# State space stage: segments of y a step later, reloads carried to the next pair, x loaded by ScalarE

## The chip, the cores and the metric

The kernel runs on one core of a Trainium2 chip. The metric is the device time of one execution in microseconds (us). Before the change the median of three runs is 9146.24 us (9144.89 to 9170.36).

## What is computed

A model in three parts: a state space network of three layers with averaging by two between them (750, 375 and 187 positions), one attention layer and one mixture of experts, each with a residual. Only the first part is touched. Cut to what matters:

```python
def _ssm_layer(x, A_log, Dp, W_dbc, W_dt, b_dt):
    A = -jnp.exp(A_log)
    dbc = jnp.einsum('ble,ce->blc', x, W_dbc)
    delta, Bm, Cm = jnp.split(dbc, [DT_RANK, DT_RANK + N_STATE], axis=-1)
    delta = jax.nn.softplus(jnp.einsum('blr,er->ble', delta, W_dt) + b_dt)
    dA = jnp.exp(delta[..., None] * A)
    dBx = (delta * x)[..., None] * Bm[:, :, None, :]
    _, hs = jax.lax.associative_scan(combine, (dA, dBx), axis=1)   # h = dA * h + dBx
    y = jnp.einsum('blen,bln->ble', hs, Cm)
    return y + Dp * x
for i in range(3):
    x = _ssm_layer(x, A_log[i], ...)
    if i < 2:
        x = x[:, :l // 2 * 2].reshape(b, l // 2, 2, d).mean(axis=2)
h = x
h = h + attention(layernorm(h))
h = h + experts(layernorm(h))
```

with 64 batch rows, 64 features e and 64 states n.

## The kernel before

`state_space_layers` works through 32 pairs of batch rows. The 128 partitions hold 64 states times the 2 rows of the pair. A **step** is one scan on DVE over 750 elements (748 in the last layer): one feature of layer 0, two of layer 1, four of layer 2. So a pair has 64 + 32 + 16 = 112 steps, which this document numbers 0 to 111 (layer, or stage, 1 begins at step 64, stage 2 at 96). For each step

- SP loads `b_x` (delta times x of the step's features, the same for all states) from DRAM, two steps at a time into one of four slots (L435, 750 KB). A slot is free once the scans of the two steps in it are done, and its next load is for six steps on.
- POOL multiplies it by `b_in` (L727 and L730).
- PE spreads delta over the partitions into `ps_d`, a ring of three (L821); the spread of step k waits for the scan of step k - 3.
- ACT makes the decay of it, exp in place (L597).
- DVE scans, `h <- ps_d, b_x` (L690).

`h` has two halves, each for a group of a quarter of a stage's steps. When a group's last scan is done, y is made of it in **segments** of 64 positions (`segment`, L850, four matmuls each; 12, 6 and 3 segments per group in the three stages) through one bank `ps_y`; ACT copies each pair of segments to `y_sb` (L615), SP stores it to DRAM (`store_set`, L448) and, some steps later, reloads it in another order as `y_nat` (`load_y`, L468, eight small DMAs per group in four pairs). The last group's segments of stages 0 and 1 are done two per step in the next stage. A scan that begins a group waits until the segments of the group before the last (at a stage's second group: of the whole previous stage) have left its half of h.

Beside this runs the **chain**: the operands of the next layer, or of the next pair's layer 0, in small steps in fixed order. "mean" and "mixed" (or "turn" and "turned" for the loaded x) give the layer's input; "z", "exp", "more", "log" and then "rest", "raised", "logged", "delta" form 1 - (1 + e), + e, + log(1 + e), + relu in PSUM, where e is exp(-abs(z)); "high", "u", "middle", "low" split delta in three parts; "ustore" and "stack" move them; "b" and "c" give `b_in` and `c_out`. "last" adds up the result of a pair. "keep1", "keep2" halve x on POOL. Each chain step waits for the one before by the semaphore `chain_done`.

The order on every engine comes from one list, `iteration_plan`: for each step "main", then the segments, then reloads that are due (`FETCH_LAG` steps after a group's last segment), then chain steps by `DELAY`, `AFTER` and `START`, then loads and POOL's products, which run ahead. All engines go through the same list and do what is theirs, in that order. An iteration takes stage 0 of one pair, stage 1 of the one before, stage 2 of the one before that; the chain steps that stand in an iteration belong to neighbouring pairs.

The segment of a slot is found by this line (L212), and what is still to be reloaded at the end of an iteration is put at its end (L277):

```python
q = slot - SPG[stage] - 1
...
plan += [job for _, job in to_fetch]
```

## Time and profile before

| | us |
|---|---|
| median of the runs | 9146.24 |
| the profiled execution | 9156.03 |
| its span, first to last instruction | 9154.0 |
| DVE busy | 7222.4 (79%) |
| PE busy | 6795.5 (74%) |
| POOL busy | 6174.1 (67%) |
| ACT busy | 5481.0 (60%) |

The scans of the state space stage run from about 70 us to about 7080 us; attention and experts follow. In an in-order engine the number to look for is its idle time, and which engine ended it: a row of costs ends in `busy us, mean ns | idle us <- releaser`. For DMA there is the share of the 16 DMA engines' time, for PE the clock that the throttle granted, 1.00 for 2.4 GHz and 0.50 for 1.2 GHz.

### The profile page before, as it was taken

How to read it: one execution, taken by the hardware profiler on the slowest of the kernel's cores; microseconds unless marked ns; L12 is line 12 of the kernel's file. 1: busy time of each engine (PE TensorE's matmuls, PEld its weight loads, DVE VectorE, ACT ScalarE, POOL GpSimd, SP SyncE). 2: the span in 40 equal slices, each digit the busy share in tenths (PEclk: the TensorE clock that was granted, in tenths of full speed). 3: DMA queues.
4: the chain of work that ended last, by engine and by line, in shares of the span. 5: the costliest groups of instructions: out<-in, count | busy, mean ns of one | idle time of the engine just before them, and what ended most of it. 6: DMA issues, size and time to landing. Idle time of an engine off the chain costs nothing. (4 is left out here: it accounts for less than half of the span.)

```text
span 9154.0 us, 129302 instructions
## 1 busy us (share of the span) xinstructions
PE 6795.5 (74%) x43074; PEld 2728.4 (30%) x43074; DVE 7222.4 (79%) x7063; ACT 5481.0 (60%) x11302; POOL 6174.1 (67%) x4103
## 2 busy tenths in 40 slices
PE   5777777777777777777777777777776677777888
PEld 1222222222222222222222222222222454443333
DVE  5888888888888888888888898888895555555555
ACT  4566666666666666666666666666664344443333
POOL 4788888888888888888888888888884222220000
PEclk8678777777777777777777787777775555558989
DMA  5778888878888888777788888888784333330000
GB/s 165 237 259 266 269 265 265 264 258 270 267 266 263 265 264 270 253 264 263 261 270 268 266 272 264 271 264 267 263 274 151 86 94 93 90 83 15 8 7 7
DMA packets 979162, 1937.61 MB, mean 212 GB/s; under 512 B 583752, under 2 KB 666701, under 8 KB 978589
## 3 DMA queue, kind: packets, MB, share of 16 engines
q1 hardware_dynamic: 978589, 1930.46, 65.0%
q8 instruction: 300, 4.92, 0.2%
q14 instruction: 273, 2.24, 0.1%
HBM read 1459.34 MB, written 438.45 MB: 207 GB/s over the span
## 5 line engine op out<-in xcount | busy, mean ns | idle before, releaser
L690 DVE TENSOR_TENSOR_SCAN h<-ps_d,b_x 128x750 f32<-128x750 f32 (+1 forms) x3584 | 5905.7, 1702 | 853.0 <-ACT ps_d L597 374.6
L597 ACT ACTIVATE ps_d<-ps_d,decay 128x750 f32<-128x750 f32 (+2 forms) x6144 | 3479.2, 621 | 2049.9 <-PE ps_d L821 2029.7
L727 POOL TENSOR_TENSOR b_x<-b_x,b_in 128x750 f32<-128x750 f32 x2048 | 3291.0, 1648 | 657.9 <-DMA b_x<-u_rows 482.0
L821 PE MATMUL ps_d<-stack,pick 96*128 96x238 bf16 (+6 forms) x9728 | 2175.0, 337 | 1233.3 <-DVE h L690 1161.8
L730 POOL TENSOR_TENSOR b_x<-b_x,b_in 128x750 f32<-128x750 f32 (+1 forms) x1536 | 2473.3, 1642 | 620.2 <-DMA b_x<-u_rows 619.1
L850 PE MATMUL ps_y<-h,c_out 128*32 128x256 f32 x21504 | 2050.0, 470 | 547.3 <-DVE h L690 327.6
L821 PEld LDWEIGHTS ps_d<-stack,pick 96*128 96x128 bf16 x9728 | 744.6, 105 | 2945.4 <-DVE h L690 1936.4
L615 ACT ACTIVATE y_sb<-ps_y 128x512 f32<-128x512 f32 (+1 forms) x1408 | 827.0, 587 | 224.3 <-PE ps_y L850 213.1
L850 PEld LDWEIGHTS ps_y<-h,c_out 128*32 128x32 f32 x21504 | 503.0, 121 | 1428.0 <-ACT y_sb L615 525.9
L1256 POOL TENSOR_TENSOR root<-root,power 96x2 f32<-96x2 f32 x128 | 89.3, 697 | 757.0 <-DVE root L983 757.0
L1634 POOL TENSOR_TENSOR root_ffn<-root_ffn,power_ffn 125x3 f32<-125x3 f32 x32 | 27.2, 849 | 708.6 <-DVE root_ffn L983 708.6
L1597 DVE TENSOR_TENSOR weighted<-ps_m,active 128x375 f32<-128x375 f32 x512 | 257.5, 545 | 301.9 <-ACT active L1479 300.3
L1163 ACT ACTIVATE probsT<-ps_t 96x384 f32<-96x384 f32 (+1 forms) x256 | 124.3, 486 | 413.8 <-PE ps_t L1332 413.8
L1479 ACT ACTIVATE active<-ps_h,b 128x375 f32<-128x375 f32 x512 | 261.4, 567 | 101.5 <-PE ps_h L1652 100.7
L1332 PE MATMUL ps_t<-ident_att,scores 96*96 96x96 f32 (+1 forms) x1024 | 219.7, 367 | 56.2 <-DVE scores L1232 51.6
L1659 PE MATMUL ps_m<-mix_parts,select 112*128 112x375 bf16 x512 | 158.5, 345 | 137.9 <-DVE weighted L1597 121.4
L1652 PE MATMUL ps_h<-xT_ffn,w 64*128 64x375 f32 x1024 | 252.0, 570 | 0.0
L1265 POOL TENSOR_TENSOR rel_sc<-rel_sc,nothing 96x260 f32<-96x260 f32 (+3 forms) x256 | 230.8, 929 | 13.5 <-ACT rel_sc L1145 13.4
L1689 PE MATMUL ps_o<-weighted,w 128*64 128x375 f32 x1024 | 232.8, 535 | 0.6 <-DVE weighted L1597 0.6
L1156 ACT ACTIVATE scores<-scores,top 96x187 f32<-96x187 f32 x512 | 224.8, 441 | 9.0 <-DVE top L1220 4.8
L769 PEld LDWEIGHTS ps_r<-halver,y_nat 64*128 64x128 f32 (+2 forms) x1152 | 190.6, 243 | 92.5 <-issue 61.9
L769 PE MATMUL ps_r<-halver,y_nat 64*128 64x32 f32 (+2 forms) x1152 | 213.2, 327 | 0.3
(158 smaller groups left out, 5666.7 us busy)
## 6 DMA issues: line engine op xcount, KB each, us to landing
b_x<-u_rows SPq DMA_DIRECT2D x1536, 750.0 KB, 5.7
y_scratch<-y_sb SPq DMA_DIRECT2D x384, 768.0 KB, 7.1
b_x<-u_rows SPq DMA_DIRECT2D x256, 748.0 KB, 5.9
spread<-rel_sc SPq DMA_DIRECT2D x128, 423.0 KB
y_scratch<-y_sb SPq DMA_DIRECT2D x128, 384.0 KB, 4.9
pos<-spread SPq DMA_DIRECT2D x128, 280.5 KB
stack<-part SPq DMA_DIRECT2D x96, 187.5 KB, 5.6
y_nat<-y_scratch SPq DMA_DIRECT2D x1024, 12.0 KB, 4.0
```

The lines of the kernel that those rows point to most:

```text
L597: last = act.activation(d, d, ACT.Exp, scale=decay[:, stage, e:e + 1])
L615: act.activation(to, ps_y[:, 0:256 * segs], ACT.Copy).then_inc(y_copied, 1)
L690: dve.tensor_tensor_scan(h[:, g % 2, place * wide:(place + 1) * wide], ps_d[:, d_slot(stage, s), 0:wide], b_x[:, slot, half:half + wide], ...
L727: last = pool.tensor_tensor(b_u, b_u, b_in[0][:, 0:n], ALU.mult)
L730: last = pool.tensor_tensor(b_u, b_u, b_in[stage][:, None, 0:n].to_broadcast([128, f, n]), ALU.mult)
L769: last = pe.matmul(ps_r[:, a:a + rows // 2], y_nat[kind - 1][0:rows, c, :, :].rearrange("q b e -> q (b e)"), halver[0:rows, 0:rows // 2], ...
L821: last = pe.matmul(to[:, a:b], pick[:, r, :], stack[stage][:, q, a - j * n:b - j * n], start=True, stop=True)
L850: last = pe.matmul(to.rearrange("p (l e) -> p e l", e=GE), c_out[stage][:, piece, :, :].rearrange("p b l -> p (b l)"), states, start=True, ...
L1479: act.activation(active[:, p % 2, j, :], ps_h[:, p % 2, j, 0:tokens], ACT.Relu, bias=b1[:, e:e + 1]).then_inc(hidden_active, 1)
L1597: dve.tensor_tensor(weighted[:, p % 2, j, :], ps_m[:, j, 0:tokens], active[:, p % 2, j, :], ALU.mult)\
L1652: last = pe.matmul(ps_h[:, p % 2, j, 0:tokens], w1[rows, p, :], xT[rows, place, :], start=True, stop=True)
L1689: last = pe.matmul(ps_o[j * E:(j + 1) * E, 0:tokens], w2[:, 2 * p + j, :], weighted[:, p % 2, j, :], start=p == 0 and j == 1, stop=p == pa ...
```

## The change

- Segments stand later: `SEG_LAG` gives two steps later in stage 0 and one in stages 1 and 2. Their copies, stores and reloads follow; the last two reloaded groups of a pair, and for stage 2 its group 2's last segment, fall into the next iteration.
- Reloads that are open at the end of an iteration are handed to the next one and come there one pair per step, where before all of them stood at the end.
- The chain gets a step "less": ACT makes 1 - (1 + e), in place, in `t_more`. "rest" then is one matmul with `ident`, where before it was one with `minus` and one with `ones`.
- "last" is three chain steps, one per segment of the result, where before it was one.
- The x of the next pair is loaded from ACT's queue, and stands, with "stack" and the rest of the chain before it, some four steps later.
- The chain of the second half of an iteration may begin at step 62 or when the first is through; `FOLLOWS` gives the chain that each stage's operands wait for.

```diff
--- before.py
+++ after.py
...
 FETCH_LAG = (6, 5, 3)
+SEG_LAG = (3, 2, 2)
...
         s += [("z", h), ("zout", h)]
-    s += [("exp", 0), ("more", 0), ("log", 0)]
+    s += [("exp", 0), ("more", 0), ("less", 0), ("log", 0)]
...
 CHAINS = {0: chain(0), 1: chain(1), 2: chain(2), "keep1": [("keep", 0)], "keep2": [("keep", 0)],
-          "last": [("last", 0), ("lastout", 0), ("laststore", 0), ("laststore", 1)]}
...
+          "last": [("last", c) for c in range(SEGS[2])] + [("lastout", 0), ("laststore", 0), ("laststore", 1)]}
...
+AFTER = {("low", "rest"): 3, ("low", "b"): 3, ("stack", "b"): 0, ("xload", "b"): 0, ("laststore", "laststore"): 1, ("keep", "mean"): 3, ("last", "last"): 1}
+START = (2, 62)
+FOLLOWS = ("keep2", "last", "keep1")
...
-    q = slot - SPG[stage] - 1
+    q = slot - SPG[stage] - SEG_LAG[stage]
...
 def iteration_plan(i):
+
+    return plan_and_rest(i)[0]
+
...
+@lru_cache(maxsize=None)
+def plan_and_rest(i):
...
     plan, to_fetch, todo, begin = [], [], [], 0
+    if i > 0:
+        to_fetch = [[wait, (what, stage, lag + 1, g, t)] for wait, (what, stage, lag, g, t) in plan_and_rest(i - 1)[1]]
...
         prior, lag = ((2, 1), (0, 0), (1, 0))[stage]
         spilled = has(i - lag, prior)
         if stage < 2:
-            assert not todo
-            todo, begin = list(ahead[stage]), sum(STEPS[:stage]) + START[stage]
+            todo, begin = todo + ahead[stage], max(begin, START[stage])
...
-    plan += [job for _, job in to_fetch]
+    if i == ITERATIONS:
+        plan, to_fetch = plan + [job for _, job in to_fetch], []
     plan += [("load",) + f for f in to_load + units_ahead]
     plan += [("feed",) + f for f in to_feed + ahead_of_time]
-    return plan
+    return plan, to_fetch
...
-        return chain_before(i, "keep2" if stage == 0 else "keep1")
+        return chain_before(i, FOLLOWS[stage])
...
-        def load_x(pair, b, users=0):
-
-            if due(users):
-                sp.wait_ge(chain_done, users)
-            sp.dma_start(x_nat[:, :, b, :], x[pair, b]).then_inc(x_loaded, 16)
-
-        for b in range(2):
-            load_x(0, b)
...
-                elif what[0] == "chain" and what[2][0] == "xload":
-                    if runs(i, 0):
-                        load_x(i + 1, what[2][1], chained(i, 2, ("delta", 0)))
...
-                if what == ("chain", "keep1", ("keep", 0)) and runs(i, 0) and not runs(i, 2):
-                    for b in range(2):
-                        load_x(i + 1, b, chain_before(i, "keep1"))
...
+        def load_x(pair, b, users=0):
+
+            if due(users):
+                act.wait_ge(chain_done, users)
+            act.dma_start(x_nat[:, :, b, :], x[pair, b]).then_inc(x_loaded, 16)
+
+        for b in range(2):
+            load_x(0, b)
...
             name, half = step
+            if name == "xload" and runs(i, 0):
+                load_x(i + 1, half, chained(i, 2, ("delta", 0)))
+            elif name == "keep" and kind == "keep1" and runs(i, 0) and not runs(i, 2):
+                for b in range(2):
+                    load_x(i + 1, b, chain_before(i, "keep1"))
...
             elif name == "more":
                 act.wait_ge(chain_done, previous)
                 act.activation(t_more[:, 0:n], t_decay[:, 0:n], ACT.Identity, bias=1.0).then_inc(chain_done, 1)
+            elif name == "less":
+                act.wait_ge(chain_done, previous)
+                act.activation(t_more[:, 0:n], t_more[:, 0:n], ACT.Identity, scale=-1.0, bias=1.0).then_inc(chain_done, 1)
...
         def chain_step(i, kind, step):
             name, half = step
...
-            elif name == "rest":
+            elif name in ("rest", "raised", "logged", "delta"):
                 pe.wait_ge(chain_done, chained(i, kind, step) - 1)
                 a, b = HALVES[kind][half]
-                pe.matmul(ps_r[:, 0:b - a], minus[:, :], t_more[:, a:b], start=True, stop=False)
-                pe.matmul(ps_r[:, 0:b - a], ones[:, 0:128], ones[:, 0:b - a], start=False, stop=False)\
-                  .then_inc(chain_done, 1)
-            elif name in ("raised", "logged", "delta"):
-                pe.wait_ge(chain_done, chained(i, kind, step) - 1)
-                a, b = HALVES[kind][half]
-                term = {"raised": t_decay, "logged": t_delta, "delta": t_relu}[name]
-                pe.matmul(ps_r[:, 0:b - a], ident[:, :], term[:, a:b], start=False, stop=name == "delta")\
+                term = {"rest": t_more, "raised": t_decay, "logged": t_delta, "delta": t_relu}[name]
+                pe.matmul(ps_r[:, 0:b - a], ident[:, :], term[:, a:b], start=name == "rest", stop=name == "delta")\
                   .then_inc(chain_done, 1)
...
             elif name == "last":
                 pe.wait_ge(chain_done, chained(i, kind, step) - 1)
-                for g in (GROUPS - 2, GROUPS - 1):
-                    pe.wait_ge(y_loaded[2][g % 2], load_count(i - 1, 2, g))
-                for c in range(SEGS[2]):
-                    rows = min(SEG, LENGTHS[2] - c * SEG)
-                    to = ps_r[0:rows, 128 * c:128 * c + 128]
-                    pe.matmul(to, xT[2][:, c * SEG:c * SEG + rows], skip[:, 2, :], start=True, stop=False)
-                    last = pe.matmul(to, ident[0:rows, 0:rows],
-                                     y_nat[2][0:rows, c, :, :].rearrange("q b e -> q (b e)"), start=False, stop=True)
-                last.then_inc(chain_done, 1)
+                c = half
+                if c == 0:
+                    for g in (GROUPS - 2, GROUPS - 1):
+                        pe.wait_ge(y_loaded[2][g % 2], load_count(i - 1, 2, g))
+                rows = min(SEG, LENGTHS[2] - c * SEG)
+                to = ps_r[0:rows, 128 * c:128 * c + 128]
+                pe.matmul(to, xT[2][:, c * SEG:c * SEG + rows], skip[:, 2, :], start=True, stop=False)
+                pe.matmul(to, ident[0:rows, 0:rows], y_nat[2][0:rows, c, :, :].rearrange("q b e -> q (b e)"),
+                          start=False, stop=True).then_inc(chain_done, 1)
```

How the order moves, at three places. In the rows, b_x of 1x1500 or 1x1496 is a load of two steps, y_nat of 16x3x16 a reload of stage 2, of 16x6x16 of stage 1.

SP at the end of one pair and the start of the next, before:

```order
L435 DMA b_x<-u_rows 128x1x1500
L468 DMA y_nat<-y_scratch 16x3x16 x2
L448 DMA y_scratch<-y_sb 128x768
L468 DMA y_nat<-y_scratch 16x3x16 x14
L435 DMA b_x<-u_rows 128x1x1500 x2
```

and after:

```order
L435 DMA b_x<-u_rows 128x1x1500
L468 DMA y_nat<-y_scratch 16x3x16 x4
L435 DMA b_x<-u_rows 128x1x1500
L448 DMA y_scratch<-y_sb 128x768
L468 DMA y_nat<-y_scratch 16x3x16 x4
L435 DMA b_x<-u_rows 128x1x1500
```

The block of fourteen reloads is gone; four stand between one b_x load and the next.

SP around step 56, where x is loaded (`t_delta` is the buffer that it shares), before:

```order
L448 DMA y_scratch<-y_sb 128x1536
L408 DMA stack<-part 32x4x187
L395 DMA t_delta<-in_x_dram 125x6x64
L435 DMA b_x<-u_rows 128x1x1500
L395 DMA t_delta<-in_x_dram 125x6x64
L435 DMA b_x<-u_rows 128x1x1500 x2
```

and ACT around step 59 after:

```order
L607 ACTIVATE ps_d<-ps_d,decay 128x750
L512 DMA t_delta<-in_x_dram 125x6x64
L607 ACTIVATE ps_d<-ps_d,decay 128x750
L625 ACTIVATE y_sb<-ps_y 128x512
L512 DMA t_delta<-in_x_dram 125x6x64
L607 ACTIVATE ps_d<-ps_d,decay 128x750
L585 ACTIVATE b_in<-ps_r 128x187
```

Both x loads left SP, and stand on ACT between the decays of neighbouring steps.

PE in stage 1, from step 71 to 73 before (three rows of ps_d are the spread of one step), with the first z matmul of the chain:

```order
L821 MATMUL ps_d<-stack,pick 128x375
L821 MATMUL ps_d<-stack,pick 128x137
L821 MATMUL ps_d<-stack,pick 128x238
L850 MATMUL ps_y<-h,c_out 32x16x16 x4
L776 MATMUL ps_r<-xT,w_delta 128x384
```

and from step 71 to 72 after:

```order
L852 MATMUL ps_y<-h,c_out 32x16x16 x8
L823 MATMUL ps_d<-stack,pick 128x375
L823 MATMUL ps_d<-stack,pick 128x137
L823 MATMUL ps_d<-stack,pick 128x238
L852 MATMUL ps_y<-h,c_out 32x16x16 x8
L784 MATMUL ps_r<-xT,w_delta 128x384
```

The last two segments of stage 0 (x8) now stand behind the spread of step 72, whose scan begins a group; before, they stood two steps earlier, and z stood behind the first segment of stage 1.

## Rows read from the trace of the kernel before

**Rows 1.** The page's costliest group: line, engine, operation, tiles, count | busy, mean ns | idle.

```profile
L690 DVE TENSOR_TENSOR_SCAN h<-ps_d,b_x 128x750 f32<-128x750 f32 (+1 forms) x3584 | 5905.7, 1702 | 853.0 <-ACT ps_d L597 374.6
```

**Rows 2.** Windows: length, PE, PEld, DVE, ACT, POOL busy, PEclk, DMA share, GB/s.

```profile
3018.30:3232.30 214.00, 162.98 (x1102) 59.03 (x1094) 189.08 (x128) 145.63 (x280) 181.38 (x115) 0.76 0.81 266
3137.60:3232.30 94.70, 71.11 (x570) 28.61 (x562) 82.29 (x54) 71.95 (x169) 78.17 (x50) 0.81 0.87 280
```

**Rows 3.** Timeline of DVE in that pair: start, length, instructions [idle before].

```profile
3032.67 19.43 DVE L690 TENSOR_TENSOR_SCAN h<-ps_d,b_x 128x750 f32<-128x750 f32 x12 [4.22 <-POOL b_x L727]
```

**Rows 4.** Scans by line: whole pair, then windows from 3018.3, 3050, 3080, 3120, 3142, 3171, 3203.

```profile
L690 DVE TENSOR_TENSOR_SCAN h<-ps_d,b_x 128x750 f32<-128x750 f32 (+1 forms) x112 | 184.7, 1703 | 24.8 <-ACT ps_d L597 11.1 <-POOL b_x L727 8.8 <-PE ps_y L850 1.8
...
L690 DVE TENSOR_TENSOR_SCAN h<-ps_d,b_x 128x750 f32<-128x750 f32 x7 | 11.6, 1705 | 5.8 <-POOL b_x L727 5.8
...
L690 DVE TENSOR_TENSOR_SCAN h<-ps_d,b_x 128x750 f32<-128x750 f32 x5 | 8.5, 1709 | 1.4 <-ACT ps_d L597 1.4
...
L690 DVE TENSOR_TENSOR_SCAN h<-ps_d,b_x 128x750 f32<-128x750 f32 x4 | 6.9, 1720 | 2.2 <-ACT ps_d L597 2.1
...
L690 DVE TENSOR_TENSOR_SCAN h<-ps_d,b_x 128x750 f32<-128x750 f32 x10 | 16.4, 1699 | 4.3 <-POOL b_x L727 3.0 <-issue 1.3
...
L690 DVE TENSOR_TENSOR_SCAN h<-ps_d,b_x 128x750 f32<-128x750 f32 x10 | 16.7, 1707 | 3.6 <-ACT ps_d L597 3.0 <-POOL b_x L730 0.6
...
L690 DVE TENSOR_TENSOR_SCAN h<-ps_d,b_x 128x750 f32<-128x750 f32 x4 | 6.9, 1720 | 3.7 <-ACT ps_d L597 3.2 <-POOL b_x L730 0.5
...
L690 DVE TENSOR_TENSOR_SCAN h<-ps_d,b_x 128x748 f32<-128x748 f32 x15 | 25.0, 1704 | 3.7 <-PE ps_y L850 1.8 <-ACT ps_d L597 1.3 <-POOL b_x L730 0.5
```

**Rows 5.** Timelines of SP (SPq) and of POOL at the hand-over to this pair.

```profile
3018.06 7.63 SPq L468 DMA_DIRECT2D y_nat<-y_scratch  x14
3025.74 1.17 SPq L435 DMA_DIRECT2D b_x<-u_rows  x2
...
3030.87 6.43 POOL L727 TENSOR_TENSOR b_x<-b_x,b_in 128x750 f32<-128x750 f32 x4 [4.31 <-DMA b_x<-u_rows]
```

**Rows 6.** Timeline of SP: x loads around step 56; two in a row, first iterations.

```profile
3120.45 0.87 SPq L395 DMA_DIRECT2D t_delta<-in_x_dram  x1
3121.36 5.26 SPq L435 DMA_DIRECT2D b_x<-u_rows  x1
...
168.86 3.75 SPq L395 DMA_DIRECT2D t_delta<-in_x_dram  x2
```

**Rows 7.** The page's DMA issues: count, size of each, median us to landing.

```profile
b_x<-u_rows SPq DMA_DIRECT2D x1536, 750.0 KB, 5.7
```

**Rows 8.** Timeline of PE in steps 81 to 84, and the window (columns as rows 2).

```profile
3170.24 0.49 PE L782 MATMUL ps_r<-ones 1*128 1x384 bf16 x1
3170.67 0.81 PE L821 MATMUL ps_d<-stack,pick 96*128 96x375 bf16 x3
3171.41 1.08 PE L850 MATMUL ps_y<-h,c_out 128*32 128x256 f32 x8
...
3176.81 0.64 PE L850 MATMUL ps_y<-h,c_out 128*32 128x256 f32 x8
...
3169.50:3173.00 3.50, 3.50 (x15) 1.08 (x14) 1.76 (x2) 1.39 (x3) 3.50 (x3) 0.50 1.09 370
3176.00:3180.00 4.00, 4.00 (x37) 1.56 (x35) 3.52 (x3) 2.87 (x7) 4.00 (x4) 1.00 0.30 66
```

**Rows 9.** Timeline of PE: a group's first segment at step 73; part of "last".

```profile
3152.45 1.08 PE L850 MATMUL ps_y<-h,c_out 128*32 128x256 f32 x8 [1.11 <-DVE h L690]
...
3078.63 0.68 PE L808 MATMUL ps_r<-y_nat,ident 59*59 59x128 f32 x2
```

**Rows 10.** Timeline of POOL before the scan of step 106.

```profile
3216.84 3.23 POOL L730 TENSOR_TENSOR b_x<-b_x,b_in 128x748 f32<-128x748 f32 x2 [3.89 <-DMA b_x<-u_rows]
```

**Rows 11.** Timeline of ACT in stage 1: copy of y, and "more".

```profile
3163.53 0.63 ACT L615 ACTIVATE y_sb<-ps_y 128x512 f32<-128x512 f32 x1
...
3165.63 0.89 ACT L560 ACTIVATE t_more<-t_decay 128x750 f32<-128x750 f32 x1
```

## What I predicted, and how

> **What bounds the kernel now.** I read the page's cost groups first: the scan on DVE (L690) is busy 5905.7 us of 9154.0 and has 853.0 us of idle time in front of it, the largest part of which, 374.6, ACT ends [rows 1]. The attention and expert stages are not touched, so everything lies in the state space stage, which does the same work for each of 32 pairs of batch rows. I took one pair of it, from the scan of step 0 at 3018.3 to that of the next pair at 3232.3: 214.0 us, DVE busy 189.08, POOL 181.38, ACT 145.63, DMA share 0.81, PE at a mean granted clock of 0.76 [rows 2]. Twelve scans in a row without a wait take 19.43 us, so one step is 1.62 us [rows 3]. The pair's 112 steps are 181.3, and the chain's own operations on DVE 189.08 - 184.7 = 4.4 [rows 2, 4]. A pair could not be shorter than 185.7; 28.3 us are lost.
>
> The seven stretches of [rows 4] hold 24.7 us of shown idle time in front of scans, so 28.3 / 24.7 = 1.15 us are lost per us shown (a scan that has waited doesn't overlap the one before it). In order: 5.8 at the hand-over between pairs (POOL), 1.4 and 2.2 in stage 0 (ACT, which waits for PE), 4.3 around the change from stage 0 to 1 (POOL and "issue"), 3.6 and 3.7 in stage 1 (mostly PE behind ACT), 3.7 in stage 2. What ends last in each:
>
> - Hand-over: SP issues fourteen small reloads of y_nat in 7.63 us and only behind them the b_x loads; POOL waits 4.31 for the data, the scan 4.22 for POOL [rows 3, 5].
> - Change of stage: an x load takes 0.87 us to issue, but the b_x load behind it 5.26 [rows 6]. b_x comes late, and POOL and DVE wait.
> - Elsewhere PE: at the lower clock level (1.2 GHz, 0.50 in [rows 8]) a segment of y takes 1.08 us and the spreading of delta 0.81, and a step that has both and a chain matmul can't be done in 1.62; PE is busy the whole 3.50 us there. At 2.4 GHz a segment takes 0.64.
>
> **The change part by part** (in shown idle per pair; the factor 1.15 comes at the end).
>
> *Open reloads carried over.* Instead of seven pairs of reloads at the end, one pair goes out in each of steps 0 to 10. A pair of issues is 7.63 / 7 = 1.09 us and a b_x issue 1.17 / 2 = 0.59 in every second step [rows 5]: 1.4 us of SP per step of 1.62. SP keeps up, and the b_x loads of steps 6 and 8 go out when their slot is free. A load then has six steps, 9.7 us, less POOL's 1.6, against a median landing of 5.7 [rows 7]. The 4.2 of this wait go; the rest of the 5.8 stays (1.4 at step 0, where POOL waits for the last c_out, and 0.2). What was reloaded is read at step 33, more than twenty steps later. Taken: 4.2, at least 3.5, since two stores in these steps can still hold SP.
>
> *x loaded by ScalarE.* SP's b_x loads no longer stand behind x: at best all 4.3 go. The cost moves to ACT in steps 59 and 60, and to what is queued behind it there, the decays (L597), for which DVE waits. Two x issues in a row took 3.75 [rows 6], so the second can hold its engine for 2.9, about 2 more than the first; no row shows an x load in front of an ACTIVATE. ACT is busy 145.63 of 214.0 [rows 2], a third of each step is free, which covers the first issue over two steps and not all of the second. The same 1500 pieces also still pass the DMA engines that bring b_x. The nearest rows give from 4.3 gained to 2.0 lost; I take 2.3 gained, since the shorter issue (0.87) is nearer to what an engine with an empty queue of its own will see, and keep 2.0 for the second issue and the shared transfers.
>
> The Trainium skill (Trace Analysis, section DMA Instruction — HWDGE) says that the block that generates descriptors is shared by the two sequencers that issue such DMAs, and locked while one uses it. By that rule the b_x issue would go on waiting for x, and this part would bring nothing; the second rival is the case in which that happens.
>
> *Segments later, ones dropped, result in three steps (PE).* The matmul with ones is 0.49 [rows 8]; four of them leave each pair, one behind each "rest". And a group's first segment stood where PE had to wait for the group's last scan, 1.11 in [rows 9]; now PE reaches it after that scan. Where PE is late anyway, this time returns.
>  Steps 17 to 20: ones and one segment fewer between "rest" and "logged", 0.49 + 1.08 of PE against 1.4 idle. Since less work also lets the clock rise later, 0.8.
>  Steps 32 to 37: "last" is six pairs of matmuls of 0.68 [rows 9], some 4 us between two spreads; cut in three it is 1.36 per step, which with a spread (0.81) is still more than 1.62. Of 2.2 I take 1.1.
>  Steps 66 to 75: the wait of 1.11 goes; the six steps with two segments each and the z matmuls stay. Of 3.6 I take 0.8.
>  Steps 81 to 84: ones (0.49) and about half of the wait. "raised", "logged" and "delta" still stand beside a segment each. Of 3.7 I take 1.0.
>  Stage 2: 0.2.
>  Together 3.9, between 0 (the clock takes it back) and 7.
>
> *b_x in stage 2.* POOL waits 3.89 for data at step 106 [rows 10], when SP had a y store and a pair of reloads more ahead of that load than it will have now: both come a step later. The stretch shows 3.7 idle [rows 4], of which about 2.3 belong to late b_x (0.5 shown as POOL, and the 1.8 shown as PE, where POOL's operation ended just as late); I take 1.1. With a DMA share of 0.87 over these 94.7 us [rows 2] the two stages can't fall below 82 us; I ask some 4 us of them, so this bound is not met.
>
> *What is added.* "less" is one more ACTIVATE per chain, 0.89 for 750 columns [rows 11]; in steps 77 to 80 four of this kind now follow each other beside the decays: 0 to 0.8, taken 0.3. And as the segments end later, h is free later: the scans of steps 72, 100, 104, 108 and 0 now wait for a segment that stands in the same step of PE. PE does it behind the spread, which may start two steps, 3.2 us, ahead of the scan. A spread of 0.5 to 0.81, ACT's copy of 0.63 [rows 11] and one or two segments of 0.64 fit into that; at 1.08 each they just miss it. Taken 0.8, between 0 and 12 (the slower rival).
>
> Sum: 4.2 + 2.3 + 3.9 + 1.1 - 0.3 - 0.8 = 10.4 shown, x 1.15 = 12.0 us per pair. The first pair has no such hand-over and the last one runs its later stages alone, so I count 31: 371 us. The profiled execution took 9156.0, 10 more than the median of the runs, 9146: 9146 - 371 = 8775.
>
> **Rivals.**
> 1. PE stays the bound: its clock rises later by as much as its work shrinks, and the 3.9 don't come. For it: PE was at 1.2 GHz where the stall of steps 81 to 84 began [rows 8]. Against: work and waits leave PE in any case. 6.5 x 1.15 x 31 = 232: 8915.
> 2. The x load still stops b_x, or stops ACT. For it: the 3.75 for two in a row [rows 6]. Against: SP's long issues may come only from its own queue, which x filled. 10.4 - 2.3 - 2.0 = 6.1, 217: 8930.
> 3. Everything goes well: x gives 4.3, b_x 2.3, and nothing new waits. 10.4 + 2.0 + 1.2 + 1.1 = 14.7, 524: 8620.
> 4. Slower, by the reuse of h. With PE at 1.2 GHz through stages 1 and 2, steps 67 to 72 need 0.81 + 2 x 1.0 = 2.8 each against 1.62 (1.0: segments overlap by their ends), 7.2 too much, less 1.4 of lead: scan 72 waits 5.8. Step 100 likewise 3 x 1.2 - 1.4 = 2.2; steps 104, 108 and 0 a copy and a segment, 1.5 each, 4.5. With "less" at 1.3 that is 13.8, against 7.3 won (6.5 of rival 1 and the 0.8 taken off there). It decides the sign from 7.3 per pair on; here 6.5 more are lost than won, 9146 + 232 = 9378. Against: PE's clock is 0.81 over these stages [rows 2].
> 5. The change doesn't do what it says: the waits on SP's queue turn into waits for the data itself, since DMA is at 0.81 to 0.87, and take up all of it. 9146.
>
> **How the numbers follow.** The forecast, 8775 (8650 to 8860), 0.49; rival 1 0.18, rival 2 0.13, rival 3 0.08, rival 4 0.07, rival 5 0.05. Faster by over 0.3% (27 us, about what a measurement of this kernel can tell from no change): 0.88; within it 0.05; slower 0.07. The range runs from 8580, a little beyond rival 3, to 9000, which is rivals 1 and 2 together (10.4 - 3.9 - 2.3 = 4.2, 150 us, 8996). It leaves out rivals 4 and 5 and some edges of the others, 0.2.
>
> **What would show it.** Hand-over: no wait of POOL for b_x in steps 5 to 8. x: b_x issues of 0.5 to 0.6 on SP around step 60; the length of ACT's second x issue, and whether a scan waits for ACT behind it. PE: no segment that waits for DVE; idle before the scans of steps 82 to 84 of about 2.7. Reuse: scans that wait for PE's ps_y at steps 72, 100, 104, 108. A pair should take about 202 us; above 206 one of the rivals holds, and scans that wait for ps_y for more than 7 us per pair would turn the sign.

## The result, and the profile after

The changed kernel takes 9065.28 us (median of 4 runs, 9024.67 to 9080.47) against 9158.3 for the kernel before on the same chip: a ratio of 0.9891, 95% interval 0.9853 to 0.9929. That is faster, as forecast, but 290 us above the 8775 of the forecast and 65 above the upper end of the range. The profiled execution took 9062.46, with a span of 9060.7.

The page of the changed kernel: its costliest groups that answer to [rows 1] and to the waits of PE and POOL, and, from the page's list of DMA queues, ScalarE's own queue, which is new.

```profile
q10 hardware_dynamic: 48320, 12.29, 0.8%
...
L698 DVE TENSOR_TENSOR_SCAN h<-ps_d,b_x 128x750 f32<-128x750 f32 (+1 forms) x3584 | 5889.2, 1700 | 780.0 <-ACT ps_d L607 504.3
...
L735 POOL TENSOR_TENSOR b_x<-b_x,b_in 128x750 f32<-128x750 f32 x2048 | 3289.9, 1645 | 407.4 <-DMA b_x<-u_rows 215.8
...
L738 POOL TENSOR_TENSOR b_x<-b_x,b_in 128x750 f32<-128x750 f32 (+1 forms) x1536 | 2476.7, 1643 | 774.0 <-DMA b_x<-u_rows 771.2
L852 PE MATMUL ps_y<-h,c_out 128*32 128x256 f32 x21504 | 2026.6, 465 | 261.0 <-ACT y_sb L625 250.3
...
L763 PE MATMUL ps_r<-ident,t_delta 125*128 125x125 f32 x192 | 45.8, 363 | 310.7 <-DMA t_delta<-in_x_dram 276.2
```

The idle time before the scans fell only from 853.0 to 780.0 us, and the part that ACT ends rose from 374.6 [rows 1] to 504.3. The last row is the new thing: PE's transposes of x ("turn") stood idle for 276.2 us until x had arrived. In the kernel before, the same group shows this:

```profile
L755 PE MATMUL ps_r<-ident,t_delta 125*128 125x125 f32 x192 | 35.9, 297 | 33.8 <-DVE ones L637 29.4 <-DMA t_delta<-in_x_dram 3.1 <-ACT xT L540 1.3
```

One pair of the changed kernel, in the form of [rows 2] and [rows 4]: first the window of the whole pair (2991.2 to 3206.0), then the scans by line in the windows from 2991.2, 3043.5, 3089.2, 3105.1, 3136.6, 3157.0 and 3175.3 (steps 0, 31, 57, 65, 77, 87 and 97).

```profile
2991.17:3206.03 214.86, 154.63 (x1091) 57.49 (x1090) 188.80 (x128) 145.81 (x282) 181.26 (x115) 0.79 0.82 265
```

```profile
L698 DVE TENSOR_TENSOR_SCAN h<-ps_d,b_x 128x750 f32<-128x750 f32 x15 | 24.5, 1700 | 2.0 <-PE ps_y L852 1.6 <-POOL b_x L735 0.4
...
L698 DVE TENSOR_TENSOR_SCAN h<-ps_d,b_x 128x750 f32<-128x750 f32 x11 | 18.3, 1705 | 2.3 <-ACT ps_d L607 1.2 <-POOL b_x L735 1.0
...
L698 DVE TENSOR_TENSOR_SCAN h<-ps_d,b_x 128x750 f32<-128x750 f32 x10 | 16.4, 1701 | 2.8 <-POOL b_x L738 1.5 <-ACT ps_d L607 1.3
L698 DVE TENSOR_TENSOR_SCAN h<-ps_d,b_x 128x750 f32<-128x750 f32 x13 | 21.8, 1709 | 12.9 <-ACT ps_d L607 10.8 <-POOL b_x L738 2.0
L698 DVE TENSOR_TENSOR_SCAN h<-ps_d,b_x 128x750 f32<-128x750 f32 x12 | 20.1, 1706 | 2.8 <-ACT ps_d L607 2.8
L698 DVE TENSOR_TENSOR_SCAN h<-ps_d,b_x 128x750 f32<-128x750 f32 (+1 forms) x11 | 18.4, 1706 | 0.4 <-ACT ps_d L607 0.4
L698 DVE TENSOR_TENSOR_SCAN h<-ps_d,b_x 128x748 f32<-128x748 f32 x16 | 26.2, 1695 | 4.2 <-POOL b_x L738 3.5 <-ACT ps_d L607 0.7
```

Read against [rows 4], the hand-over is gone (5.8 to 2.0) and steps 87 to 96 hardly wait. All of it is lost again in one stretch, steps 65 to 76, with 12.9 us. ACT ends 10.8 of them, but ACT is not the cause. The timelines of ACT, SP and PE in that pair say what is:

```profile
3089.89 0.80 ACTq L512 DMA_DIRECT2D t_delta<-in_x_dram  x1
...
3092.10 3.92 ACTq L512 DMA_DIRECT2D t_delta<-in_x_dram  x1
...
3096.07 0.86 ACT L607 ACTIVATE ps_d<-ps_d,decay 128x750 f32<-128x750 f32 x1 [3.20 <-issue]
...
3094.15 5.19 SPq L435 DMA_DIRECT2D b_x<-u_rows  x2
...
3114.57 0.86 PE L763 MATMUL ps_r<-ident,t_delta 125*128 125x125 f32 x3 [11.74 <-DMA t_delta<-in_x_dram]
```

The second x issue holds ACT for 3.92 us, and a decay behind it starts 3.20 late. The row of SP is not one long stop: it holds two b_x issues with a pause of 4.05 us between them, in which SP waits for the scan that frees the slot. Their lengths (least, median, most, in ns):

```profile
L435 SPq DMA_DIRECT2D b_x<-u_rows x2: 569/570/570, 3094.2 to 3098.8; - x2
```

So SP issued a b_x load in 0.57 us at 3094.15, in the middle of ACT's 3.92 us (3092.10 to 3096.02). Then x isn't there when PE comes to its turn: PE stands still for 11.74 us, with the spreading of delta for the next scans behind it in its order, so ACT has no decays to make and DVE nothing to scan. From the first x issue to the turn are 24.7 us here. In the kernel before it was from 3120.45 [rows 6] to the turn at step 67:

```profile
3142.82 0.54 PE L755 MATMUL ps_r<-ident,t_delta 125*128 125x125 f32 x3
```

22.4 us, without a wait. Two things differ. The first is the order of the program: before, the x loads stood at steps 55 and 56 and the turn at 67; now they stand at 59 and 60 ("less" in the two chains ahead of them, two steps, and the result in three steps in place of one, two more) and the turn at 66. The lead went from 12 steps, 19 us, to 7 steps, 11 us. The second is the queue. x is 1500 pieces of 256 bytes, and the records of the DMA packets show when the last of them was moved: in these two pairs 12.4 us after the first x issue before, from SP's queue, and 24.0 us in the changed kernel, from ACT's. The kernel before had ten microseconds to spare, and the changed one is late by more than its shorter lead alone explains.

### The profile page after: what moved, and what is told of

The parts are those of the page before. It is cut to its first block and busy times, and to the rows that moved or that the text cites. A ratio compares the mean times of both kernels' runs of the same rounds, so it can differ in the third digit from the quotient of the medians.

```text
span 9060.7 us, 129140 instructions
## 1 busy us (share of the span) xinstructions
PE 6707.8 (74%) x42946; PEld 2747.8 (30%) x42946; DVE 7202.9 (79%) x7061; ACT 5503.4 (61%) x11398; POOL 6177.0 (68%) x4103
## 3 DMA queue, kind: packets, MB, share of 16 engines
q10 hardware_dynamic: 48320, 12.29, 0.8%
## 5 line engine op out<-in xcount | busy, mean ns | idle before, releaser
L698 DVE TENSOR_TENSOR_SCAN h<-ps_d,b_x 128x750 f32<-128x750 f32 (+1 forms) x3584 | 5889.2, 1700 | 780.0 <-ACT ps_d L607 504.3
L852 PE MATMUL ps_y<-h,c_out 128*32 128x256 f32 x21504 | 2026.6, 465 | 261.0 <-ACT y_sb L625 250.3
L823 PEld LDWEIGHTS ps_d<-stack,pick 96*128 96x128 bf16 x9728 | 774.0, 107 | 2856.9 <-DVE h L698 2084.5
L763 PE MATMUL ps_r<-ident,t_delta 125*128 125x125 f32 x192 | 45.8, 363 | 310.7 <-DMA t_delta<-in_x_dram 276.2
L1267 POOL TENSOR_TENSOR rel_sc<-rel_sc,nothing 96x260 f32<-96x260 f32 (+3 forms) x256 | 231.0, 930 | 13.5 <-ACT rel_sc L1147 13.3
L790 PE MATMUL ps_r<-t_more,ident 128*128 128x384 f32 (+3 forms) x256 | 165.5, 744 | 82.3 <-ACT t_delta L564 76.8
```

What stands on the lines that cost most here:

```text
L698: dve.tensor_tensor_scan(h[:, g % 2, place * wide:(place + 1) * wide], ps_d[:, d_slot(stage, s), 0:wide], b_x[:, slot, half:half + wide], ...
L823: last = pe.matmul(to[:, a:b], pick[:, r, :], stack[stage][:, q, a - j * n:b - j * n], start=True, stop=True)
L852: last = pe.matmul(to.rearrange("p (l e) -> p e l", e=GE), c_out[stage][:, piece, :, :].rearrange("p b l -> p (b l)"), states, start=True, ...
```

## The experiments

Each was timed against the kernel before on the same chip. The chips differ between experiments, and the kernel before has medians of 9152 to 9166 us on them, so a difference between the times of two experiments can be off by some 15 us; where it matters, the difference of the ratios is given too. Two tables at the end of this section bring the runs together: when x arrives, and how long each stretch of a pair takes.

### Which engine issues x, and in how many pieces

`e1_x_on_sync`: the changed kernel with the two x loads on SP, at the same steps.

```diff
-            act.dma_start(x_nat[:, :, b, :], x[pair, b]).then_inc(x_loaded, 16)
+            sp.dma_start(x_nat[:, :, b, :], x[pair, b]).then_inc(x_loaded, 16)
```

> The changed kernel with the x loads issued by SP again, in the same two steps (59, 60). Theory A (x on ACT is what ate the gain: its second issue holds ACT, and its pieces come late beside b_x, so PE's turn waits some 9 us): the PE wait for x and the ACT hold go, the b_x waits of the kernel before (about 4 us per pair) return; net 5 us per pair less than the changed kernel, about 8905 (8870 to 8960). Theory B (the gain was lost to the later segments and x only covers that): DVE's idle time moves to waits for PE or ps_y, 9030 to 9080.

Measured: 8890.85 us, ratio 0.9721 (0.9703 to 0.9738). With x back on SP the change brings 2.8% in place of 1.1%, in theory A's range (174 us by the medians, 156 by the ratios). Both of its parts are there: per pair, steps 57 to 64, where ACT was held, take 2.8 us less than in the changed kernel, and steps 65 to 76, where PE waits for x, 3.4 less. The waits for b_x that theory A had coming back at the first place don't show as time: it takes 13.6 us there, and 13.5 without any x (e13).

`e2_before_x_on_act`: the opposite, the kernel before with its x loads on ScalarE, at steps 55 and 56.

```diff
-            sp.dma_start(x_nat[:, :, b, :], x[pair, b]).then_inc(x_loaded, 16)
+            act.dma_start(x_nat[:, :, b, :], x[pair, b]).then_inc(x_loaded, 16)
```

> The kernel before with this one part of the change: x loads issued by ACT, where its plan has them (steps 55 and 56, turn at 67). Theory A: turn stands 11 to 12 steps behind the loads, about 18 us, so PE waits little or not; b_x's 4 us per pair go and an ACT hold of 2 to 3 us comes: 9080 to 9150 against 9158. Theory B: SP's relief comes whole, 9030.

Measured: 9152.95 us, ratio 1.0002 (0.9991 to 1.0012). There, the same move neither costs nor brings anything, just above theory A's range. The relief of SP did come: the lengths of the b_x issues between 1000 and 6000 us (least, median, most, in ns), before and in e2, are

```profile
L435 SPq DMA_DIRECT2D b_x<-u_rows x1299: 512/519/5432, 1002.6 to 5997.8; - x186
```

```profile
L426 SPq DMA_DIRECT2D b_x<-u_rows x1301: 512/519/1710, 1002.9 to 5997.2; - x186
```

The longest fell from 5.43 us to 1.71, and steps 57 to 64 take 2.0 us less per pair. Steps 65 to 76 take 1.5 more. And x comes later from ScalarE's queue here too, 23.1 us after its first issue against 11.7, which twelve steps of lead just cover. So ScalarE as issuer isn't expensive by itself; with five steps less of lead it is.

`e3_x_16_engines_act` and `e4_x_16_engines_sync`: the changed kernel and e1, each x load cut by rows. A load of 125 rows is 750 pieces of 256 bytes. The 48320 packets of queue q10, shown above, are 64 times 755: besides its 750 pieces each load has 5 packets of 4 bytes, which I read as one from each DMA engine that took part. In e3 they are 49856, 64 times 779: 29 short ones, 16 for the 112 rows and 13 for the 13.

```diff
-            act.dma_start(x_nat[:, :, b, :], x[pair, b]).then_inc(x_loaded, 16)
+            for a, z in ((0, 112), (112, TURN)):
+                act.dma_start(x_nat[a:z, :, b, :], x[pair, b, a:z]).then_inc(x_loaded, 16)
```

> The changed kernel with each x load cut in two by partitions, 112 and 13, so that its pieces can be dealt to more DMA engines; still issued by ACT. If the lateness comes from few engines that carry 150 pieces each beside b_x (theory A1), x lands in a few us, PE's wait and most of ACT's hold go: 8.7 us per pair, about 8800 (8760 to 8860). If it is the number of pieces or the descriptor block that counts (A2), nothing changes: 9040 to 9080. Theory B: 9030 to 9080.

> As the run before it, but issued by SP. A1: b_x issues behind x take no longer than others, so this is as good as or better than ACT: 8780 to 8850. A2: like x on SP uncut, about 8905.

Measured: 8862.77 us, ratio 0.9679 (0.966 to 0.9699), and 8805.27 us, ratio 0.9621 (0.9602 to 0.964): e3 ends 3 us above the range of A1, e4 in it. The page's row of the turn in e1, e3 and e4, in this order:

```profile
L765 PE MATMUL ps_r<-ident,t_delta 125*128 125x125 f32 x192 | 45.8, 363 | 205.5 <-DMA t_delta<-in_x_dram 167.2 <-DVE c_out L648 28.9 <-POOL kept L721 8.2
```

```profile
L764 PE MATMUL ps_r<-ident,t_delta 125*128 125x125 f32 x192 | 46.6, 368 | 194.5 <-DMA t_delta<-in_x_dram 128.3 <-POOL kept L720 36.1 <-DVE c_out L647 28.9
```

```profile
L766 PE MATMUL ps_r<-ident,t_delta 125*128 125x125 f32 x192 | 46.0, 364 | 132.3 <-DMA t_delta<-in_x_dram 63.9 <-POOL kept L722 38.4 <-DVE c_out L649 28.9
```

The wait for x goes 276.2, 167.2, 128.3, 63.9 and the time 9065, 8891, 8863, 8805. They fall together. The last piece of x comes 23.6, 12.6, 12.5 and 9.3 us after the first issue, against 11 us of lead.

### How early x is issued

`e6_x_earlier_scalar` is the changed kernel with x uncut and on ScalarE, but at steps 52 and 53. `e5_x_earlier_sync` is e4 with the same move.

```diff
+    if k == 2:
+        s[-2:-2] = [("xload", b) for b in range(2)]
...
-    s += [("xload", b) for b in range(2)] if k == 2 else []
+    s += [("pause", b) for b in range(2)] if k == 2 else []
```

> The changed kernel, x still issued by ScalarE in two uncut loads, with both moved from steps 59 and 60 to 52 and 53; nothing else moves. It parts the two prices of the x loads on ScalarE: that x comes late for TensorE's turn, and that the second issue holds ScalarE (4 us). If lateness is the larger one: the turn's wait for x, 202.2 us in the stretch 1000 to 6000 us, falls under 20 and the time from 9065 to 8800 to 8850 us. If the held ScalarE is the larger one: the turn's wait goes too, but the idle time before the scans that wait for ScalarE stays near 388 us in that stretch (265 with the loads on SyncE), and the kernel stays at 8930 to 9000 us. My estimate lies between: 8880 us.

> The kernel of e4_x_16_engines_sync (x loaded by SyncE, each load cut into rows 0:112 and 112:125) with both x loads moved from steps 59 and 60 of the pair to 52 and 53, the first at which their buffer is free; everything else keeps its step. Theory A (x costs what it costs because it is not there when TensorE turns it at step 66): in e4 that turn still waits 33.1 us in the stretch 1000 to 6000 us, 33.1 / 5000 x 8802 = 58 us of the kernel; with 7 more steps of lead that wait is gone: 8750 us (8735 to 8775). Rival (the transfer only moves into another crowded stretch, where four reload pairs and the stores of u stand on the same queue): the turn's wait goes, waits of GpSimd for b_x around steps 54 to 62 come in its place: 8800 to 8860 us.

Measured: e6 8824.78 us, ratio 0.9631 (0.9603 to 0.9659), 240 us below the changed kernel by nothing but seven steps of lead. The turn waits 23.7 us in all of the kernel. So the lateness was the larger price by far, as the first of the two theories had it; my own estimate, 8880, was too high. The hold stays, though; ACT's timeline in one pair of e6:

```profile
2972.41 4.09 ACTq L514 DMA_DIRECT2D t_delta<-in_x_dram  x1
2976.55 0.86 ACT L609 ACTIVATE ps_d<-ps_d,decay 128x750 f32<-128x750 f32 x1 [3.30 <-issue]
```

e5: 8857.49 us, ratio 0.9657 (0.963 to 0.9685), 52 us slower than e4 (33 by the ratios), in the rival's range: the turn's wait is gone there too (19.1 us in the kernel), but SP is now full. Its timeline from step 52 on, in one pair:

```profile
2977.67 1.60 SPq L407 DMA_DIRECT2D t_delta<-in_x_dram  x2
2979.31 1.89 SPq L480 DMA_DIRECT2D y_nat<-y_scratch  x2
2981.26 1.70 SPq L407 DMA_DIRECT2D t_delta<-in_x_dram  x2
2983.00 0.58 SPq L447 DMA_DIRECT2D b_x<-u_rows  x1
2983.63 2.04 SPq L480 DMA_DIRECT2D y_nat<-y_scratch  x4
2985.78 1.21 SPq L432 DMA_DIRECT2D u_rows<-t_decay  x2
2987.03 0.59 SPq L447 DMA_DIRECT2D b_x<-u_rows  x1
```

It issues without a break, 9.9 us for six steps of 1.62, and the b_x loads behind it leave late: steps 57 to 64 take 15.9 us per pair against 13.8 in e4. For a load this early ScalarE's own queue is the better place; on SP the later steps, e4, are as good as e6.

`e9_x_apart_scalar`: ScalarE, cut, and the two loads apart, at steps 52 and 58.

```diff
+    if k == 2:
+        s[-2:-2] = [("xload", 0)]
...
-    s += [("xload", b) for b in range(2)] if k == 2 else []
+    s += [("xload", 1), ("pause", 0), ("pause", 1)] if k == 2 else []
```

> The changed kernel, x issued by ScalarE, each load cut into rows 0:112 and 112:125, the first at step 52 and the second at step 58 of the pair, in place of both uncut at 59 and 60. It asks what holds ScalarE in the second issue. Theory A (the pieces of the first load that the queue hasn't moved yet): with six steps, 10 us, between them the queue is empty again, each of the four issues takes under 1.2 us, and the stops of ScalarE in e6 (steps 52 and 53, 1.8 us per pair, 56 us of the kernel) are gone; x is there at step 66: 8750 to 8790 us. Rival (a load of 750 pieces holds its issuer for itself, however empty the queue): an issue stays at 2 us or more, and each load costs a scan some idle time: 8810 to 8860 us.

Measured: 8826.3 us, ratio 0.9637 (0.9621 to 0.9653). The lengths of the x issues (least, median, most) in the window 3000 to 3700 us, first of e6, then of e9:

```profile
L514 ACTq DMA_DIRECT2D t_delta<-in_x_dram x6: 792/2464/4199, 3176.4 to 3589.1; - x6
```

```profile
L515 ACTq DMA_DIRECT2D t_delta<-in_x_dram x12: 616/774/1317, 3163.7 to 3581.1; - x12
```

The issues are as in theory A, all short. That a load of 750 pieces doesn't hold its issuer by itself was to be seen before: the first x issue of a pair, uncut, takes 0.8 us in the changed kernel and in e6, and only the second is long. e9 changes two things at once, though, the cut and the distance, and the cut alone, with both loads side by side (e3), had left issues of up to 2.29 us. The time isn't as in theory A: 8826 is in the rival's range, level with e6. The hold is gone from steps 39 to 56 (1.8 us per pair less than e6), but steps 57 to 64 take 1.0 more and steps 65 to 76 0.6 more. The second load now travels beside the b_x loads of those steps; whether that is why no run shows.

### What x costs altogether

`e13_changed_without_x` and `e14_before_without_x`: only the first pair's x is loaded; every later pair turns what is left in the buffer, so these two kernels don't compute the model. They show what the transfers and the waits for them cost.

```diff
             if due(users):
-                act.wait_ge(chain_done, users)
+                return
...
-                pe.wait_ge(x_loaded, linear(i, [(32, 1)]) + 32)
+                pe.wait_ge(x_loaded, 32)
```

> The changed kernel with x loaded for the first pair alone (each later pair turns what stands in the buffer): no x load is issued by ScalarE, none travels beside the loads of b_x, and TensorE's turn never waits for one. It measures the whole price of the x loads in the changed kernel. Theory A (the loss against the forecast is the x loads'): of e4's 204.1 us per pair the stretch of steps 57 to 76 keeps about 34.5 of 37.1: 8725 us (8690 to 8760), so 340 us of the changed kernel's 9065 are x. Rival (the turn and its neighbours are slow by the clock and by b_x alone): 8790 us or more, about e4.

> The kernel before with x loaded for the first pair alone. Together with e13 it gives what the change is worth without x: the forecast's terms without that of x are 10.4 - 2.3 = 8.1 us per pair, times 1.15 and 31, 289 us. Theory A (x on SyncE cost the kernel before up to 4.3 us per pair shown idle at steps 60 to 66, 150 us): 9000 us (8960 to 9060), and e13 lies 275 us below it. Rival (x cost nothing there, since the stretch waits for b_x anyway): 9110 to 9150 us, and all the rest of the change is worth 400 us.

Measured: 8768.49 us, ratio 0.9577 (0.956 to 0.9594), and 9078.56 us, ratio 0.9916 (0.9899 to 0.9933). Both lie between theory A and its rival. x costs the kernel before 87 us (9165.88 on that chip less 9078.56) and the changed kernel 297 (9065.28 less 8768.49; 288 by the ratios). Without x the rest of the change is worth 310 us, and these two were measured on one chip.

### The other parts alone

`e7_before_carried_reloads`: the kernel before with the carried reloads and nothing else.

```diff
+    if i > 0:
+        to_fetch = [[wait, (what, stage, lag + 1, g, t)] for wait, (what, stage, lag, g, t) in plan_and_rest(i - 1)[1]]
...
-    plan += [job for _, job in to_fetch]
+    if i == ITERATIONS:
+        plan, to_fetch = plan + [job for _, job in to_fetch], []
```

> The kernel before with one part of the change alone: the reloads of y that are open at the end of a pair's plan are carried over to the steps of the next one, where before all were issued in one go at the hand-over. The forecast gave this part 4.2 us per pair shown idle, times 1.15 and 31 pairs: 150 us, so 9002 us (8990 to 9030). Rival (the queue of SyncE is full there anyway, and the reloads only delay the loads of b_x some steps later): 9110 to 9150 us.

Measured: 9075.59 us, ratio 0.9905 (0.9871 to 0.9938): 87 us won, where theory and rival had 150 and 40 or less. What DVE waits for between 1000 and 6000 us, first before, then in e7 (us in total, times, longest):

```profile
DVE h L690 <- ACT ps_d L597: 276.4, 297, 2.5
...
DVE h L690 <- POOL b_x L727: 203.7, 107, 5.2
```

```profile
DVE h L700 <- ACT ps_d L607: 339.8, 347, 2.6
DVE h L700 <- POOL b_x L737: 105.2, 85, 3.1
```

The waits for POOL in stage 0 fell by 98.5 us, 4.2 for each of the 23.3 pairs in that window, exactly the term. But 63.4, 2.7 per pair, came back as waits for ACT. About half of that shows as time, 31 steps later: per pair, steps 0 to 8 take 4.2 us less than before and steps 31 to 38 take 1.4 more. From the start of scan 31 to that of scan 38 it is 14.1 us in most pairs before and 17.4 in three; of pairs 3 to 30, 5 took 15.8 us or more before and 18 in e7. With 31 pairs, 4.2 less 1.4 is 87 us, as measured (the whole pair, with small changes elsewhere, has 2.4 less): the factor 1.15 didn't apply to this wait, and a third of what was won was given back. Windows of such stretches (length, PE, PEld, DVE, ACT, POOL busy, PEclk, DMA share), a slow and a quick one of e7:

```profile
2824.72:2842.09 17.37, 17.33 (x85) 6.56 (x86) 11.91 (x8) 7.28 (x12) 17.37 (x12) 0.50 0.69 236
3040.60:3054.66 14.06, 13.35 (x90) 5.11 (x94) 11.71 (x8) 7.72 (x14) 14.06 (x10) 0.76 0.78 280
```

PE is busy for all of the first one at 1.2 GHz (0.50); half of the second one (0.76) is at 2.4. It is the same work: the result's and the mean's matmuls between two spreads. I take it that the carried reloads shift when the clock rises against that place in the pair; no run holds the clock still to show it.

`e8_segments_at_once`: e4 with the segments of y at the steps of before.

```diff
-SEG_LAG = (3, 2, 2)
+SEG_LAG = (1, 1, 1)
```

> The kernel of e4_x_16_engines_sync with the segments of y back at the steps of before (one step after the group's last scan in all three stages, in place of three, two and two). Theory (a segment placed too early stops TensorE in front of a scan that is not done, and the spread matmuls of the next steps stand behind it): waits of TensorE for scans come back before the segments, the scans lose 1.5 to 2.5 us per pair: 8850 to 8885 us. Rival (the waits were for cover only; earlier segments free h sooner, and the reloads of stage 2 leave one step sooner, so the waits for b_x at steps 107 and 108 shrink by as much): 8790 to 8825 us.

Measured: 8961.11 us, ratio 0.9772 (0.9746 to 0.9799), 156 us slower than e4 (138 by the ratios), above the theory's range as well, where the loss was at most 80. PE waits for scans before segments again, in that window:

```profile
PE ps_y L855 <- DVE h L701: 298.5, 263, 1.6
```

`e16_stage2_segments_at_once` and `e17_stages_1_2_segments_at_once`: e10 (below) with the lags (3, 2, 1) and (3, 1, 1).

> The kernel of e10_result_in_one_step (8790 us) with the third stage's segments of y, and with them its stores and reloads, one step earlier, where the kernel before has them (one step after the group's last scan in place of two). It asks whether the wait for b_x before the scan of step 108 (POOL waits 3.34 us there in the changed kernel) comes from where these reloads stand on SyncE's queue. If it does: the waits of GpSimd for b_x in stage 2 shrink and the pair loses 1 to 2 us: 8730 to 8760 us. Rival (it is the second stage's stores and reloads, moved by the same step, that stand ahead of that load): 8785 to 8800 us here, and the gain comes in e17.

> The kernel of e10_result_in_one_step (8790 us) with the segments of y of both the second and the third stage one step earlier, as in the kernel before; only the first stage keeps its later ones. Theory (the second stage's reload pairs, which now meet the stacks and stores of steps 99 to 101, hold back the load for step 108): steps 104 to 111 win the 2 us per pair that separate the changed kernel from the one before there; against that, a group's first segment in stage 1 stops TensorE again (about 1.2 us, three times a pair), which costs 2 to 3 us per pair at steps 73 to 100. Both together: 8790 to 8830 us. If nothing but the second stage's segments held TensorE in e8 (8961 us) it would be 8870 us or more.

Measured: 8764.49 us, ratio 0.9567 (0.9547 to 0.9588), and 8855.47 us, ratio 0.9666 (0.9645 to 0.9687), against 8790 for e10. The third stage's segments are better where they were, by some 25 us (its interval overlaps that of e10, so this is at the limit of what can be told). It is not for the reason in the theory of e16. Between 1000 and 6000 us, first e10, then e16:

```profile
POOL b_x L741 <- DMA b_x<-u_rows: 340.5, 260, 4.8
DVE h L701 <- PE ps_y L855: 40.1, 28, 1.6
```

```profile
POOL b_x L741 <- DMA b_x<-u_rows: 342.7, 272, 5.1
DVE h L701 <- PE ps_y L855: 7.9, 8, 1.8
```

POOL waits for b_x as long as before. What nearly goes is the wait of step 0's scan for `ps_y`, but the scans' waits for POOL's products of stage 0 rise by as much at that place (15.6 to 50.0); what makes the 25 us stays open. Moving the second stage's back as well loses 91 us (65 against e10, where I had 0 to 40). Of e8's 156 us, what is left, some 91, is then the first stage's, if the three add up.

`e10_result_in_one_step` and `e11_rest_by_minus_and_ones`: e4 with one of the two other edits undone, empty steps in the place of those that go.

```diff
-          "last": [("last", c) for c in range(SEGS[2])] + [("lastout", 0), ...
+          "last": [("pause", 0), ("last", 0), ("pause", 1), ("lastout", 0), ...
```

```diff
-            elif name in ("rest", "raised", "logged", "delta"):
+            elif name == "rest":
...
+                pe.matmul(ps_r[:, 0:b - a], minus[:, :], t_more[:, a:b], start=True, stop=False)
+                pe.matmul(ps_r[:, 0:b - a], ones[:, 0:128], ones[:, 0:b - a], start=False, stop=False)\
```

> The kernel of e4_x_16_engines_sync with the result of the third stage (last) made in one step again, at step 34, with empty steps in place of the other two, so that all else keeps its step. The forecast gave the cut into three steps most of 1.1 us per pair shown idle at steps 32 to 37: undone it should cost 1.1 x 1.15 x 31 = 39 us: 8845 us (8830 to 8860). Rival (the stop at the mean of stage 2, now steps 38 and 39, has taken over what the cut won, and runs beside a faster clock if TensorE has idled before it): 8800 to 8825 us.

> The kernel of e4_x_16_engines_sync with 1-(1+e) made on TensorE again, by the pass through minus the identity and the pass over ones, in place of ScalarE's less; an empty step stands where less stood. The forecast priced less at 0.3 us per pair lost on ScalarE and most of 1.0 us won at steps 81 to 84: undone it should cost (1.0 - 0.3) x 1.15 x 31 = 25 us: 8830 us (8815 to 8845). Rival (the pass over ones lies in idle time of TensorE, so only less's 0.9 us on ScalarE is saved): 8790 to 8800 us.

Measured: 8789.94 us, ratio 0.9594 (0.9577 to 0.961), and 8887.29 us, ratio 0.9706 (0.9689 to 0.9722). The cut of the result brings nothing; undone, the kernel is 15 us quicker, about what can be told. The passes through minus and ones cost 82 us, three times the 25 of the theory, and most of it, 1.7 of 2.7 us per pair, at a place to which I had given no gain: steps 87 to 96, first e11, then e4, one pair each.

```profile
3052.29:3072.91 20.62, 16.56 (x109) 6.49 (x109) 17.87 (x14) 12.76 (x31) 14.44 (x10) 0.75 0.71 254
```

```profile
3025.36:3043.15 17.79, 14.45 (x108) 6.01 (x108) 17.79 (x15) 12.70 (x31) 15.82 (x11) 0.80 0.84 298
```

`e12_mean_in_three` (e9 with the mean in steps of two pieces) and `e15_sync_mean_and_result` (e4 with that and e10's edit):

```diff
-MEAN = 3
+MEAN = (0, 3, 2)
```

> The kernel of e9_x_apart_scalar with the mean of the second stage in three steps of two pieces (38, 39, 40) in place of two of three; the third stage's preparation runs one step later from there to step 59. In e4 the scans stand still for 2.6 us per pair at steps 39 and 40, behind ScalarE, which waits for TensorE's spread that stands behind the mean. Theory: with a piece less in each of the two steps (0.25 to 0.5 us by the clock) 1 to 1.5 us of it are gone, 31 to 46 us: 40 us below e9. Rival (the stop is that of the first step, with the product over kept, and of the half clock there; it only moves): within 12 us of e9.

> The kernel of e4_x_16_engines_sync with both gains found beside it: the third stage's result in one step (e10) and the mean of the second stage in three steps of two pieces (e12). Theory (they touch steps 34 and 38 to 40, so they add): e4's 8805, less 15, less 34: 8756 us (8740 to 8775). Rival (both win the same idle time at steps 35 to 40, the half clock being what is left): 8785 to 8800 us.

Measured: 8792.03 us, ratio 0.9595 (0.9579 to 0.9611), and 8792.49 us, ratio 0.9593 (0.9576 to 0.961). Alone it wins 34 us, near the 40 expected; on top of e10 nothing, which is the rival: both edits seem to win the same idle time behind the mean.

The runs with x in them, by lead (steps from the first x issue to PE's turn), by the time from the first x issue to the end of x's last packet of 256 bytes (median over the 31 later pairs, from the records of the DMA packets), and by the turn's idle time that the arrival of x ended, in the whole kernel:

| kernel | x issued by | pieces | lead, steps | x has arrived after, us | turn waits for x, us | time, us |
|---|---|---|---|---|---|---|
| before | SP | whole | 12 | 11.7 | 3.1 | 9158 |
| e2 (before) | ACT | whole | 12 | 23.1 | 8.1 | 9153 |
| changed | ACT | whole | 7 | 23.6 | 276.2 | 9065 |
| e1 | SP | whole | 7 | 12.6 | 167.2 | 8891 |
| e3 | ACT | cut | 7 | 12.5 | 128.3 | 8863 |
| e4 | SP | cut | 7 | 9.3 | 63.9 | 8805 |
| e6 | ACT | whole | 14 | 12.8 | 23.7 | 8825 |
| e9 | ACT | cut, apart | 14 and 8 | 16.6 | 19.2 | 8826 |
| e5 | SP | cut | 14 | 5.5 | 19.1 | 8857 |

Where the time of a pair goes, as means of pairs 3 to 30 in us, from the start of a stretch's first scan to that of the next stretch:

| steps | 0-8 | 31-38 | 39-56 | 57-64 | 65-76 | 87-96 | whole pair |
|---|---|---|---|---|---|---|---|
| before | 19.4 | 16.2 | 30.0 | 17.1 | 22.5 | 20.5 | 215.3 |
| e7 | 15.2 | 17.6 | 30.1 | 17.1 | 22.6 | 20.5 | 212.9 |
| e2 | 19.3 | 16.1 | 30.0 | 15.1 | 24.0 | 20.8 | 215.0 |
| e14 | 19.4 | 16.1 | 30.0 | 13.6 | 23.1 | 20.8 | 212.7 |
| changed | 15.0 | 15.5 | 31.3 | 16.4 | 29.3 | 17.9 | 213.1 |
| e1 | 14.9 | 15.5 | 31.1 | 13.6 | 25.9 | 18.0 | 206.6 |
| e6 | 15.0 | 15.4 | 33.1 | 13.3 | 22.4 | 17.8 | 204.8 |
| e9 | 14.9 | 15.2 | 31.3 | 14.3 | 23.0 | 18.0 | 204.2 |
| e13 | 14.9 | 15.2 | 30.9 | 13.5 | 22.9 | 17.9 | 202.9 |

The quickest version is e16: x on SP in cut loads, the result in one step, the first two stages' segments late and the third's not: 4.3% below the kernel before, where the change as made brings 1.1%.

## Why the prediction was wrong

The sign was right and the size wrong. The missing gain is that of one term; that the others together came out as forecast was luck.

- **The step that failed is "x loaded by ScalarE", +2.3 us per pair, kept between +4.3 and -2.0.** 2.3 x 1.15 x 31 = 82 us of gain; measured, x went from 87 us to 297, 210 of loss, or -5.9 in the same unit. Even the lower end was too kind. The two sides that I weighed exist: with x off its queue SP is free (no b_x issue of e2 takes over 1.71 us), and ACT is held (3.92 above, 2.9 expected). The upper end was too high: all of x cost the kernel before 87 us, 2.4 in the same unit and not 4.3. What decided stands in neither side. I bounded what an issue costs its engine, and never asked when x must be there: its consumer, PE's turn, was not in the sum. The order gives the lead, 12 steps before and 7, 11 us, after, and the trace of the kernel before gives the transfer, 11.7 us from SP's queue: that alone leaves the turn nothing to spare. The other half was not to be seen in that trace: from ScalarE's queue the same load takes 23 us, with either lead (e2 and the changed kernel). At a lead this short the queue makes 174 us (e1 against the changed kernel), part of it the hold of ACT.
- **All other terms together came out right, by luck.** 10.4 - 2.3 = 8.1, 289 us; e14 less e13 is 310. That hides errors of either sign:
- Hand-over, 4.2: the wait vanished as written, but e7 shows 87 us in place of 150. 4.2 us per pair were won and not 4.2 x 1.15, and 1.4 of them are given back in steps 31 to 38, where the slow pairs have the lower clock. This is what rival 1 said of PE's work, at another term and for a third of it.
- Steps 32 to 37, 1.1: cutting the result brings nothing (e10). The stall moved on to the mean at steps 38 to 40; the quick case and the slow case there differ by the clock again, 1.00 and 0.50 in these two windows of the changed kernel:

```profile
2838.31:2847.28 8.97, 8.97 (x45) 4.14 (x45) 5.13 (x4) 3.89 (x6) 8.97 (x6) 0.50 0.61 157
3056.43:3062.46 6.03, 5.56 (x50) 2.69 (x54) 5.04 (x4) 3.84 (x7) 6.03 (x5) 1.00 0.66 175
```

- Steps 17 to 20 and 81 to 84, 0.8 and 1.0: too small, as e8 (156 us) and e11 (82 us) show against the 139 us that the whole PE group had. Between the kernel before and the changed one steps 9 to 30 win 1.2 us per pair and steps 77 to 86 1.5. Steps 87 to 96, which win 2.6, were not in the sum at all.
- b_x in stage 2, +1.1: wrong in sign; steps 97 to 111 take 30.1 us in place of 29.3. POOL waits less before step 106, 1.8 us per pair in place of 4.0, but before step 108 it waits 3.9 in place of 1.0. The load of step 108, the last row of SP here, leaves some 2.7 us after its slot is free, behind reloads and stacks, and lands 8.8 us later, just before POOL goes on:

```profile
3184.62 1.19 SPq L468 DMA_DIRECT2D y_nat<-y_scratch  x2
3185.91 0.59 SPq L408 DMA_DIRECT2D stack<-part  x1
3186.54 0.63 SPq L435 DMA_DIRECT2D b_x<-u_rows  x1
...
3195.38 6.41 POOL L738 TENSOR_TENSOR b_x<-b_x,b_in 128x748 f32<-128x748 f32 x4 [3.34 <-DMA b_x<-u_rows]
```

 I had counted the store and the pair that left the queue ahead of the load of step 106, and not what then stood ahead of the next one. What of the 3.9 is the late issue and what the slow transfer no run parts.
- Reuse of h, 0.8, the slower rival's term: twice the 0.8, but far from the 7 that would turn the sign. The scans wait 38.7 us for ps_y between 1000 and 6000 us, 1.7 per pair, nearly all of it at step 0 and next to none at steps 72, 100, 104 and 108:

```profile
DVE h L698 <- PE ps_y L852: 38.7, 28, 1.6
```

- Rival 2 (8930) had the right suspect, and of its two ways the stop of ACT came true. The other didn't: SP's b_x issues became free of x, the longest 1.71 us in e2 and 1.50 in the changed kernel between 1000 and 6000 us, against 5.43 before.
- From the lock that the Trainium skill names (Perfetto Trace Analysis, section DMA Instruction — HWDGE (DVE, Sync)) I had drawn that a b_x issue would go on waiting for x on the other queue. This case's traces don't agree: in the pair above SP issued b_x in 0.57 us while ACT was held by x. That e2 brought nothing shows elsewhere: of the 2.0 us per pair that steps 57 to 64 won, 1.5 were lost in steps 65 to 76, and the scans' waits for ACT rose from the 276.4 us shown with e7 to this:

```profile
DVE h L688 <- ACT ps_d L595: 343.8, 380, 2.5
```

- What I named as signs: no long wait at the hand-over, right; b_x issues of 0.5 to 0.6 around step 60, right but for some of 1 to 1.5; a scan behind ACT's second issue, yes; no segment that waits for DVE, right (one in the whole kernel, 295 before); idle time before the scans of steps 82 to 84, 2.1 us per pair where I had 2.7; a pair of about 202 us, 214.9 in the pair above and 213.1 in the mean, and "above 206 one of the rivals holds".

What stays open: why the same load takes longer from ScalarE's queue than from SP's (23.1 us against 11.7 at steps 55 and 56, 23.6 against 12.6 at 59 and 60, 12.5 against 9.3 when it is cut). The packets of x then compete with b_x's large ones from another queue, but no run changes that share by itself. At steps 52 and 53 it takes 12.8 from ScalarE's queue, so the place matters as well. Nor does a run hold the clock still, so the third that the hand-over gave back is shown by windows and counts and not by an experiment.

## What to carry to other kernels

When a change moves a load, write down two steps, where it is issued and where its first reader stands, for both versions; the lead between them, set against the time from the issue to the last packet that the trace shows, comes before any thought of what the issue costs its engine. That time belongs to the queue and the place as well as to the load: it doubled here when the load changed queues. Edits that each insert "just one step" add up to a lead that nobody took away on purpose. A load in small pieces goes out over more DMA engines if its rows divide well (112 here, and not 125). The second of two such loads on one queue holds its issuer if it follows at once; setting them apart took the hold away, but here it won no time (e9 against e6). And before a merged row of a timeline is read as one long issue, look at the lengths of its parts: the 5.19 us above were two issues of 0.57.

## What was unexpected on the hardware

- The second of two 750-piece loads held its issuing engine for up to 7.05 us (the changed kernel's x issues between 1000 and 6000 us are below), while the first of each pair took 0.8; six steps apart and cut, none took more than 1.32 in the window shown above.

```profile
L512 ACTq DMA_DIRECT2D t_delta<-in_x_dram x46: 792/1626/7049, 1166.0 to 5846.7; - x46
```

- Of 125 rows the load used 5 of 16 DMA engines, of 112 rows all 16, by its short packets; that cut alone is worth 203 us on ScalarE (8863 against 9065) and 86 on SP (8805 against 8891).
- The same load took 11.7 us from its first issue to its last packet on the queue that also carries b_x, and 23.1 on a queue of its own (e2), where it no longer held up the issues of b_x.
- The same stretch of work took 14.06 us at a granted clock of 0.76 and 17.37 at 0.50, and after a wait elsewhere in the loop was removed the slow case came in 18 of 28 pairs in place of 5.
